# Shared expert moved wholly ahead of the routed-expert steps, routing spread over its slots, last weights cast in memory

**Profile.** The page is one execution under the profiler, slowest core; times in us unless marked ns, Lnnn a source line. Parts: engine busy times, 40 slices in busy tenths (PEclk is TensorE's granted clock), DMA queues, the critical chain, the costliest instruction groups (busy, mean ns, idle before and its releaser), DMA issues.

```text
span 1578.2 us, 19243 instructions; the slowest of 8 cores (1547.0 to 1578.2 us)
## 1 busy us (share of the span) xinstructions
PE 1199.2 (76%) x6410; PEld 554.9 (35%) x6410; DVE 664.0 (42%) x1382; ACT 524.2 (33%) x562; POOL 247.6 (16%) x274
## 2 busy tenths in 40 slices
PE   0577888697642037867879999999999999678855
PEld 0232333232111013423435555555555555333322
DVE  4147587777855305553112222222222222115667
ACT  1147879778832023310111111111111121113122
POOL 4000000000000000000223333333333332112220
PEclk9799899898965567989989999999999999888988
DMA  9999999999999999799871272726713911968763
GB/s 243 146 108 109 105 113 109 121 118 120 118 119 121 123 176 243 266 167 169 183 254 43 65 269 65 248 92 230 265 55 132 403 56 38 302 246 291 254 227 133
DMA packets 59214, 262.05 MB, mean 166 GB/s; under 512 B 24782, under 2 KB 25166, under 8 KB 50640
## 3 DMA queue, kind: packets, MB, share of 16 engines
q0 software_dynamic: 38288, 176.72, 60.4%
q1 hardware_dynamic: 18528, 79.92, 13.7%
q10 hardware_dynamic: 2304, 4.20, 0.7%
HBM read 541.45 MB, written 114.82 MB: 416 GB/s over the span
## 4 chain that ended last, share of the span: by engine, by line
PE 57%; DVE 11%; DMA 9%; ACT 8%; issue 6%; another core or an unknown queue 5%; DVEq 4%; ACTq 0%; POOL 0%; SPq 0%; POOLq 0%
PE po L724 11%; PE pg L694 11%; PE pu L700 11%; DMA wbuf<-wb,idxw 4%; ACT arg L803 4%; PE psc L501 4%; PE po L663 4%; PE pq L474 3%; PE pg L645 3%; PE pq L485 2%; DMA wrtb<-wrt 2%; PE pu L652 2%; DVE arg L982 2%; PE pB L532 1%
## 5 line engine op out<-in xcount | busy, mean ns | idle before, releaser
L803 ACT ACTIVATE arg<-arg 128x2048 bf16<-128x2048 bf16 x128 | 237.6, 1900 | 47.7 <-DVE arg L982 47.3
L854 ACT ACTIVATE sg<-pg 128x384 bf16<-128x384 f32 (+1 forms) x161 | 91.8, 571 | 420.1 <-PE pg L694 259.6
L694 PE MATMUL pg<-wbuf,xT 128*128 128x512 bf16 (+1 forms) x936 | 207.3, 365 | 26.2 <-DMA wbuf<-wb,idxw 25.0
L387 POOL DMA_INDIRECT wbuf<-wb,idxw x148 | 146.4, 989 | 424.2 <-PE pu L700 226.9
L1369 DVE TENSOR_TENSOR hb<-sg,pu 128x512 bf16<-128x512 bf16 (+1 forms) x117 | 75.2, 643 | 316.8 <-PE pu L700 316.8
L501 PE MATMUL psc<-arg,vspb 128*16 128x512 bf16 x512 | 148.2, 420 | 77.3 <-ACT arg L803 76.9
L700 PE MATMUL pu<-wbuf,xT 128*128 128x512 bf16 (+1 forms) x936 | 204.5, 361 | 0.0
L724 PE MATMUL po<-wbuf,hT 128*128 128x512 bf16 x858 | 193.5, 382 | 7.8 <-DMA wbuf<-wb,idxw 7.8
L982 DVE TENSOR_TENSOR arg<-pjw,qw 128x2048 bf16<-128x2048 bf16 x128 | 154.6, 1223 | 48.0 <-PE psc L501 44.5
L861 ACT ACTIVATE yo<-po 128x512 f32<-128x512 f32 x94 | 55.9, 597 | 257.0 <-PE po L724 215.1
L645 PE MATMUL pg<-xmfm,wbuf 128*128 128x512 bf16 x352 | 89.1, 399 | 58.9 <-DMA wbuf<-wp 58.0
(11 more groups left out here) (177 smaller groups left out, 1079.4 us busy)
## 6 DMA issues: line engine op xcount, KB each, us to landing
wb<-wp POOLq DMA_DIRECT2D x12, 2048.0 KB, 284.0
eo_d<-yo SPq DMA_DIRECT2D x39, 512.0 KB
wb<-wp POOLq DMA_DIRECT2D x6, 2816.0 KB, 336.3
wbuf<-wp POOLq DMA_DIRECT2D x6, 2048.0 KB, 57.3
wb<-wp POOLq DMA_DIRECT2D x6, 1536.0 KB, 309.1
wbuf<-wp POOLq DMA_DIRECT2D x3, 2816.0 KB, 92.7
x<-x SPq DMA_DIRECT2D x4, 2048.0 KB, 23.1
x_d<-x SPq DMA_DIRECT2D x16, 512.0 KB, 131.6
```

The lines of the kernel that those rows point to most:

```text
L387: e.indirect_dma_start(out=wbuf[b][:, PBASE[q]:PBASE[q] + PIECE[q]], out_offset=None, in_=d_wb[q][0:n * 128, :], in_offset=bass.IndirectOf ...
L694: r = e.matmul(pg[n % 2][:, 0:w], xT[j % 2][:, k * 128:(k + 1) * 128], wbuf[buf_of(j)][:, o:o + w], start=(k == 0), stop=(k == HC - 1))
L803: e.activation(arg[n % NARG][:], arg[n % NARG][:], AF.Tanh).then_inc(S["s_tanh"], 1)
```

**Old kernel.**

- time, median of 3 runs: 1569.98 us (1569.46 to 1571.66)
- profiled execution, its own time / span of its slowest core: 1579.92 / 1578.2 us
- spans of the 8 cores: 1547.0 to 1578.2 us, granted clock 0.896 to 0.902
- busy share of TensorE (PE), VectorE (DVE), ScalarE (ACT): 76%, 42%, 33%
- last addition to the attention's residual begins: 492.88 us
- first matmul of the shared expert begins: 577.18 us
- first matmul of the steps begins: 771.33 us
- last matmuls of the steps: 1400.79 us, 6.84 us long
- first expert gather of the last stage begins to land: 1413.21 us, for 12.15 us
- last stage, the residual addition on DVE (yb<-yb,x2t): 16 of 1222 ns
- granted clock of TensorE in 100 to 640 us, in 880 to 1300 us: 0.81, 1.00

**Reference program.**

```python
x = x + layernorm(attn(layernorm(x)))           # x: 8 x 2048 x 1024, one sequence per core
x = x + layernorm(ffn(layernorm(x)))

def attn(x):                                    # local additive attention, 16 neighbours
    proj, q = pad(x) @ w2, x @ w1
    score = tanh(proj[:, t:t+16] + q[:, t]) @ v
    return einsum('btk,btkh->bth', softmax(score), local(x))

def ffn(xf):                                    # 8 experts, 2 for each token, I = 1408
    scores = softmax(xf @ w_router.T)
    topk_w, topk_idx = top_k(scores, 2);  topk_w /= topk_w.sum() + 1e-20
    y = sum over the 2 chosen experts of topk_w * (silu(xf @ wg[e]) * (xf @ wu[e])) @ wd[e]
    return y + silu(xf @ wg_s) * (xf @ wu_s) @ wd_s      # the shared expert, all tokens
```

**Modification.** All four spans of the shared expert run ahead of the steps, in weight buffer 1. Two quarters of its weights are ordered before attention has ended, the other two after it. The statistics, norms and transposes of tiles 0 to 3 move to the end of attention; the rest of the routing is handled for all 16 tiles at once, in 30 numbered slots between matmul groups of spans 0 and 1. Fewer expert weights are cast during attention (4 experts and a quarter, then two more quarters), the remainder of six after it. Shared weights are no longer stored and read again. The seventh expert's are cast in memory during steps 9 to 18 instead of stored from the buffer. The last stage only mixes, normalises and adds; its residual and shared-expert tiles are loaded during the steps as far as they fit.

```diff
+K_LAST = 16
...
+N0 = NSP * IC
+M0 = TT
 M1 = M0 + NJ
...
-FORDER = [0, 1, 2, 3, 8, 9, 10, 11, 4, 5, 6, 7, 12, 13, 14, 15]
-FGROUPS = [(0, 4), (4, 8), (8, 12), (12, 15), (15, 16)]
+FGROUPS = [(0, 2), (2, 4), (4, 6), (6, 8), (8, 10), (10, 12), (12, 14), (14, 15), (15, 16)]
+NX2, NYS = 15, 8
...
+STAT_AT = {k: (6 + k,) for k in range(10)}
+ROOT_AT = {1: 1, 5: 2, 9: 3}
+XM_AT = {3: (4, 5), 4: (6, 7), 7: (8, 9), 8: (10, 11), 11: (12, 13), 12: (14, 15)}
+K_LOGITS, K_SOFT, K_FIRST, K_SECOND, K_WEIGHT, K_PLACE, K_TAB, K_PICK = 14, 14, 15, 16, 17, 18, 21, 28
+PAIR_AT = {19: range(0, 4), 20: range(4, 8), 23: range(8, 12), 24: range(12, 16),
+           25: range(16, 20), 26: range(20, 26), 27: range(26, 32)}
+NSLOT = 2 * (IC + 4)
...
-            def store_weights(row, q, sem):
-                e.dma_start(out=d_wb[q][row * 128:(row + 1) * 128, :],
-                            in_=wbuf[1][:, PBASE[q]:PBASE[q] + PIECE[q]]).then_inc(S[f"{sem}{q}"], 16)
...
             attention_over(e)
             e.wait_ge(S["s_z"], TT)
             e.dma_start(out=iota[:], in_=d_iota).then_inc(S["ld_iota"], 16)
-            for q in range(NP):
-                e.wait_ge(S[f"ld_s{q}"], 16)
-                store_weights(R_SHARED, q, "st_s")
+            def load_x2(f):
+                e.dma_start(out=x2t[f % NX2][:], in_=x2_tp[:, f, :]).then_inc(S[f"ld_f{f % NX2}"], 16)
+            def load_ysh(f):
+                e.dma_start(out=ysh[f % NYS][:], in_=ysh_tp[:, f, :]).then_inc(S[f"ld_h{f % NYS}"], 16)
...
             for m in range(M1):
-                for q in {M0: (0, 1, 2), M0 + 1: (3,)}.get(m, ()):
-                    e.wait_ge(S[f"lw{q}_1"], 16)
-                    store_weights(R_LAST, q, "st_l")
                 e.wait_ge(S["s_y"], 2 * (m + 1))
                 dst = ysh_tp[:, m, :] if m < M0 else eo_tp[:, block_of(m - M0), :]
                 e.dma_start(out=dst, in_=yo[m % 2][:]).then_inc(S[f"st_y{m % 2}"], 16)
...
-            for f in range(3):
-                load_ysh(f)
-                load_x2(f)
-            for f in range(3, 6):
-                load_x2(f)
-            e.wait_ge(S["v_ya"], 1)
-            load_ysh(3)
+                if m == M0 + 2:
+                    e.wait_ge(S["t_u"], N0)
+                    e.wait_ge(S["st_x2"], 16 * TT)
+                    for i in range(XR):
+                        e.wait_ge(S[f"st_xm{i}"], 16 * xm_uses(i))
+                    for f in range(8, NX2):
+                        load_x2(f)
+                if m == M1 - 3:
+                    e.wait_ge(S["t_o"], 2 * (m + 1))
+                    e.wait_ge(S["st_y0"], 16 * (M0 // 2))
+                    e.wait_ge(S["st_y1"], 16 * (M0 // 2))
+                    for f in range(8):
+                        load_ysh(f)
+                        load_x2(f)
...
+                if f + NYS < TT:
+                    e.wait_ge(S["v_ya"], f + 1)
+                    load_ysh(f + NYS)
+                for i in add_at(f):
+                    store_out(i)
+                if f == 3:
+                    load_x2(NX2)
...
-            for row in range(NCAST):
+            for row in range(NCAST - 2):
                 for q in range(NP):
                     cast(row, q)
-            def load_shared(q):
-                e.dma_start(out=wbuf[0][:, PBASE[q]:PBASE[q] + PIECE[q]],
-                            in_=d_wb[q][R_SHARED * 128:(R_SHARED + 1) * 128, :]).then_inc(
-                    S[f"ld_b{q}"], 16)
+            cast(NCAST - 2, 0)
...
-                n = 2 * i if i <= 3 else NCAST + 1
+                n = 2 * i if i <= 3 else NCAST if i < K_LAST else NCAST + 1
...
-                if s == 3:
-                    e.wait_ge(S[f"st_l{q}"], 16)
+                if s in (6, 7):
+                    e.wait_ge(S[f"cv_{NCAST - 1}_{q}"], 16)
+                if s == 2 * K_LAST and q == 0:
+                    e.wait_ge(S["cv_6"], 16 * NP)
...
+            e.wait_ge(S["t_q"], NSP * HC)
+            e.wait_ge(S["t_p"], NSP * HC)
+            e.wait_ge(S["t_band"], 10)
+            for q in (0, 2):
+                cast_in(1, R_SHARED, q, f"ld_s{q}")
+            for q in (1, 2):
+                cast(NCAST - 2, q)
             attention_over(e)
             e.wait_ge(S["s_z"], TT)
-            for q in range(NP):
+            for q in (1, 3):
                 cast_in(1, R_SHARED, q, f"ld_s{q}")
             e.wait_ge(S["s_xm"], TT)
             e.wait_ge(S["st_x2"], 16 * TT)
             for q in range(NP):
                 cast_in(0, R_FIRST, q, f"ld_e{q}")
+            cast(NCAST - 2, 3)
+            for q in range(NP):
+                cast(NCAST - 1, q)
             e.wait_ge(S["t_u"], IC)
+            e.wait_ge(S["t_lg"], 1)
             for i in range(3):
                 r = e.memset(xs[i][:], 0.0)
             r.then_inc(S["v_xs0"], 1)
-            for q in range(3):
-                e.wait_ge(S["t_u"], (IC + 4, IC + 8, N0)[q])
-                e.wait_ge(S[f"st_s{q}"], 16)
-                cast_in(1, R_LAST, q, f"lw{q}_1")
             e.wait_ge(S["v_idx"], 1)
             e.wait_ge(S["v_xs0"], 1)
             for i in range(XR):
                 e.wait_ge(S[f"st_xm{i}"], 16 * xm_uses(i))
             for j in range(3):
                 gather(j)
+            for q in range(3):
+                e.wait_ge(S["t_u"], N0 - IC + min(4 * q + 4, IC))
+                cast_in(1, R_LAST, q, f"lw{q}_1")
             e.wait_ge(S["t_o"], 2 * M0)
-            e.wait_ge(S["st_s3"], 16)
             cast_in(1, R_LAST, 3, "lw3_1")
             e.wait_ge(S["v_tab"], 1)
             for s in range(NJ):
...
+                if s in (9, 12, 15, 18):
+                    cast(R_LAST, s // 3 - 3)
...
-                if s == NJ - 3:
-                    for q in range(3):
-                        e.wait_ge(S["t_u"], N0 + 3 * s + q + 1)
-                        load_shared(q)
-                if s == NJ - 2:
-                    e.wait_ge(S["t_o"], 2 * (M0 + s))
-                    load_shared(3)
...
+            def logits():
+                e.wait_ge(S["v_xe"], TT)
+                for tau in range(TT):
+                    for k in range(HC):
+                        o = k * 512 + tau % 4 * 128
...
+            def ranks():
+                e.wait_ge(S["v_oh"], 1)
+                e.matmul(pth[:, 128:256], trib[:], pre[1][:, 64:192], start=True, stop=False)
+                e.matmul(pth[:, 128:256], onesb[:], pre[0][:, 56:184], start=False, stop=True)
+                e.matmul(pth[:, 256:264], onesb[:], pre[0][:, 184:192], start=True, stop=True).then_inc(
...
+            def router():
+                for k in range(NSLOT):
+                    for tau in XM_AT.get(k - 1, ()):
+                        xm_transpose(tau)
+                    if k == K_LOGITS:
+                        logits()
+                    if k == K_WEIGHT:
+                        ranks()
+                    for n in PAIR_AT.get(k - 1, ()):
+                        pair(n)
+                    if k == K_PICK + 1:
+                        pick()
                     yield
...
+            for tau in range(4):
+                xm_transpose(tau)
+            slots = router()
+            e.wait_ge(S["v_xe"], 4)
+            for g in range(NSP):
+                shared(g, slots)
             for _ in slots:
                 pass
                 h_transpose(j, 1)
             h_transpose(NJ - 1, 2)
...
-            none = iter(())
-            shared(2, N1, M1, 0, lambda q: e.wait_ge(S[f"ld_b{q}"], 16), none)
-            shared(3, N1 + IC, M1 + 4, 0, lambda q: None, none)
...
+                        norm3(tau)
+                    if k == K_SOFT + 1:
+                        e.wait_ge(S["v_lgm"], 1)
+                        e.activation(rt[:, 0:128], rt[:, 0:128], AF.Exp).then_inc(S["s_rexp"], 1)
+                    yield
...
+            for n, (lo, hi) in enumerate(FGROUPS):
+                e.wait_ge(S["v_varf"], hi)
+                e.activation(fin["r"][:, lo:hi], fin["r"][:, lo:hi], AF.Sqrt).then_inc(S["s_sqrtf"], 1)
+                e.wait_ge(S["v_afff"], n + 1)
+                for f in range(lo, hi):
+                    e.activation(yb[f % 8][:], yb[f % 8][:], AF.Identity, bias=fin["a"][:, f:f + 1],
+                                 scale=fin["r"][:, f:f + 1]).then_inc(S["s_norm"], 1)
...
+                stats3(g - (TT - 4))
                 stats2(g)
+            variance3(0)
             variance("2", TT - 4, TT)
+            affine3(0)
...
+            def router():
+                for k in range(NSLOT):
+                    if k - 1 in ROOT_AT:
+                        affine3(ROOT_AT[k - 1])
+                    for tau in STAT_AT.get(k, ()):
+                        stats3(tau)
+                    if k in ROOT_AT:
+                        variance3(ROOT_AT[k])
+                    for tau in XM_AT.get(k - 1, ()):
+                        take_xt(tau)
+                    if k == K_SOFT:
+                        soft()
+                    if k == K_FIRST:
```

(233 more changed lines are left out.)

210 lines of the change are left out of this document (45 added, 165 removed), and 4 rows, old and new, of the table SEMS.

**Predicted.** Three stretches were to decide: the wait for weights behind casts with the four spans, the steps, and the last stage. Gains 9 + 4 + 50 = 63 us, less 13 for DMA, gave 1520 us, range 1490 to 1555.

**After the run.** About level: a run takes 0.47% more time than it did.

The kernel with the change takes 1575.7 us (median of 14 runs, lowest 1570.18), the one before 1568.95 us (14 runs). The ratio is 1.0047, interval 1.0032 to 1.0063: slower by half a per cent, where 3% faster was forecast. Disturbed executions are left out of every ratio here.

The account below looks back on a forecast made before the run.

Parts of the forecast that it names:

- Attention to shared expert: Between attention and the shared expert's first matmul: weights ordered early, fewer casts ahead, start near 505 us, 72 us gained.
- The four spans: Shared expert ahead of the steps: four spans of 58 us, 232, plus some 25; steps begin near 762, about 9 gained.
- just fit: After attention about 34 MB of casts, 190 to 250 us at 133 to 175 GB/s beside 15 MB of stores, fit the spans.
- The way to a slower kernel: First steps: casts don't fit, weights complete only at 862 us, TensorE waits some 90, end about 1600; chance of slower 0.07.
- The last stage: After the steps, without matmuls and bound by DVE: ends about 120 us after them instead of 170, 50 gained.
- The steps: Expert steps: perhaps 12 us less waiting for the last weights, about 8 more at steps 0 and 1; 4 gained.
- the volume theory: Experiments' rival, ahead of the steps: DMA volume binds whatever its order, waits reappear later; first test within 10 us of 1576.

**Why the prediction was wrong.**

**The main cause.** After the change TensorE waits for 50.6 of the 65 us from about 644 to 709 us, in the second span of the shared expert. That span's finished tiles leave through two output buffers, and a 512 KB store of one lands only 39 us after it was issued, the next 34 us later. Ahead of them 11.5 MB of float32-to-bfloat16 casts in memory had been ordered (the last at about 569 us), and the DMA engines are full and move some 120 GB/s. ScalarE can't evict, TensorE can't go on. Every core shows it: 25 to 29 us of waiting for the eviction and 19 to 23 us for what follows it. With four output buffers for these tiles and two of the five casts issued earlier, nothing left out, this hole was gone and the kernel took 1542.4 us, 0.9817 of the time before, instead of 1.0047. Four buffers alone gave 0.9889, the earlier casts alone 1.0060.

**Attention to shared expert: right.** I said that it would begin near 505 us, 72 us earlier, with two quarters of its weights ordered early and fewer casts ahead. It begins at 504.9 us on the slowest core (494.4 to 507.3 on all), and before at 573.9 to 579.5.

**The four spans: the step that failed.** I said 232 us of matmuls and 25 us of routing and clock, and that the casts "just fit". On the slowest core they took 823.6 - 504.9 = 318.7 us, 62 more than 257, and 50.6 of these are the waits in the hole. The other 11 us are not taken apart; part of them is the clock, since behind the first wait 22 down matmuls took 6.58 us instead of 4.91. The term of 25 us was small in any case: with the hole gone the spans still took 286.8 us on that core, 19.4 of them waiting for normed tiles. The traffic did fit by volume: the mean DMA share over the four spans is 0.77, and it falls to 0.32 right behind the hole. That is so although the rate beside the casts was 121 to 123 GB/s, below the 133 to 175 I had counted on. What I had summed was bytes over a whole stretch. What counted was how late a small store gets behind a backlog, and how few buffers stand between that store and TensorE.

**The way to a slower kernel: right in kind, wrong in place.** I had the casts delay the first steps' weights, by 90 us. The stores of the shared expert's output were late instead, while TensorE waited for no weights from 820 to 900 us. In all the steps it waited for weights for 23.8 us on the slowest core after (19.3 + 4.5), and for 29.6 us on the same core before.

**The last stage: right.** I said about 120 us instead of 170. From the last down matmuls to the end it is 126.1 us on the slowest core after, 174.6 us on the same core before, and 120.6 us against 171.0 on the mean.

**The steps: small, as said, but in part by luck.** I said 4 us less: 12 less at the last weights, 8 more at the first two steps. They lost 4.0 us on that core and 7.6 us on the mean. The last weights did cost about 6 us less on that core (14.4 instead of 20.7), but the first steps lost a wait of 8.9 us instead of gaining 8, and waits of 9.4 us in between made up for most of it.

**Mean and slowest core.** In the profiled executions the mean span of the cores fell by 9.8 us, from 1564.8 to 1555.0, while the slowest got longer: the spans spread over 48 us instead of 31. The metric is the slowest core, and the slowest after is the same one in 13 of 14 executions. That its tokens' routing makes it wait for more weights fits its 23.8 us (the quickest core has 3.1), but was not tried by itself.

**What the volume theory keeps.** The rival account was that the bytes to be moved set the time, whatever their order, so that a gain ahead of the steps is paid back later. With the late casts issued later and apart, one of them in the second step, the steps began 23 us earlier but lasted 633.4 us on the mean instead of 617.0, so 16 of the 23 us were lost again. With two casts moved to the front and two buffers only, the waiting went to the stores of the normed tiles and the time stayed (ratio 1.0060). About 20 us of that remained with four buffers too, and there the steps of the slowest core grew by 11.1 us. Both are part of what keeps 1542.4 us above the forecast of 1520; neither was tried by itself.

**What to carry to other kernels.**

When work is moved beside a queue of bulk copies, don't only compare bytes with bandwidth. Ask for every small store in that stretch how late it lands there, and how many buffers stand behind it: here behind a two-deep ring late stores cost TensorE 50.6 us of waiting, and a four-deep one took half of it away with the same traffic. Moving part of a backlog can also hand the delay to the next ring, so look at all rings in the stretch before choosing which copies go where.

**What the runs showed of the hardware.**

Beside casts from memory to memory the DMA engines were full at 119 to 123 GB/s (share 0.96 to 1.01); in a last stage of gathers, loads and stores they reached 322 GB/s at a share of 1.00 (1460 to 1500 us, with the casts issued later and apart).

A 512 KB store took 39.25 us from SyncE's queue and 40.26 us from ScalarE's beside them; with four buffers and two casts moved to the front such stores took 2.6 to 46.4 us between 600 and 720 us, and with four buffers alone up to 86.1 us.
